# GRU kernel on one core: W_hh's maximum replaced by row sums on ScalarE, up products of the first tiles in a second PSUM bank, output-weight work moved ahead

### Which function is being tuned?

```python
x = x + down(mx(silu(gate(mx(norm(x + proj)))) * up(...)))       # 512 -> 2048 -> 512, weights quantised too
def cell(h, x):                                                   # 256 steps, one after the other
    gi = x @ W_ih + b_ih;  gh = h @ W_hh + b_hh
    r, z = sigmoid(i_r + h_r), sigmoid(i_z + h_z)
    n = tanh(i_n + r * h_n)
    return (1 - z) * n + z * h
out = x + hs @ W.T + bias + experts(hs)                           # top 2 of 16, rank 16
```

### Which lines change?

W_hh's scale is now taken from the largest sum of absolute values along a row of a chunk (ScalarE, one activation for each of four chunks, after each of the last four weight pieces) and no longer from the largest entry. The written-out activations go to an unused tile. Of the 12 up products before the recurrence, 11 go to z's bank; the silu has two buffers, so a gate product of these tiles waits for the silu before it and no longer for `inter`. Each later gate waits for both. The output weights are loaded in slot (-3, 0), and the maximum over them is taken ahead of those over W_ih.

```diff
--- before.py
+++ after.py
@@ -68,6 +68,7 @@
 SCALED = 2.0 ** 13
 LEAST = 2.0 ** -40
 FILLS = 6
+FILL_UPS = 11
 
 
 def count(tile, per_tile, more=0):
@@ -156,7 +157,7 @@
         qxT = sb("qxT", [P, KD, P], BF16)
 
         sg_gs = sb("sg_gs", [P, 2 * D])
-        gs, inter = sg_gs[:, D:2 * D], sb("inter", [P, D])
+        gs, inter = [sg_gs[:, u * D:(u + 1) * D] for u in range(2)], sb("inter", [P, D])
         fam, fe, fe16, finv = (sb(n, [P, D // MXB]) for n in ("fam", "fe", "fe16", "finv"))
         f8, f8c = sb("f8", [P, D], F8), sb("f8c", [P, D], BF16)
         qf = sb("qf", [P, D], BF16)
@@ -212,7 +213,8 @@
         rowm, rows_, rowr = sb("rowm", [1, B]), sb("rows_", [1, B]), sb("rowr", [1, B])
         acol = sb("acol", [P, 1])
 
-        chunk_max, most = sb("chunk_max", [P, KD]), sb("most", [P, 2])
+        chunk_max, row_sums, most = sb("chunk_max", [P, KD]), sb("row_sums", [P, KD]), sb("most", [P, 2])
+        unused = bt[:, :, :].rearrange("p m n -> p (m n)").bitcast(BF16)
         most_all, least, power, inverse = (sb(x, [1, 2]) for x in ("most_all", "least", "power", "inverse"))
         scale_row, scale_row_l, ones_row = sb("scale_row", [1, 4]), sb("scale_row_l", [1, 4]), sb("ones_row", [1, P])
         least_l, product = sb("least_l", [1, 2]), sb("product", [1, 2])
@@ -232,7 +234,7 @@
         x_small, x_row_ok, x_row_mm, x_scale_mm, x_scale_ok, x_hi = (
             sem(x) for x in ("x1_scale_steps", "x1_row_ready", "x1_maxima_in_row", "x1_scale_spread", "x1_scale_ready",
                              "x1T_high_part"))
-        summed = sem("tile_in_block_sums")
+        summed, summed_whh = sem("tile_in_block_sums"), sem("whh_row_sums")
         at_pe, at_act, at_dve, at_pool = sem("att_pe"), sem("att_act"), sem("att_dve"), sem("att_pool")
         w_loaded = [sem(f"w_piece_loaded{u}") for u in range(2)]
         w_small, w_y, w_abs_ok = sem("w_scales"), sem("w_scaled"), sem("w_absolute")
@@ -280,6 +282,10 @@
 
             return turn * 2 + (u + more)
 
+        def up_bank(i):
+
+            return ps_z if i < FILL_UPS else ps_up
+
         def gi_gate(c, gate):
 
             at = (c % 2 * 3 + gate) * D
@@ -380,8 +386,10 @@
                     loads(c)
                 if s == 4 and c + 5 < TILES:
                     load_x_in(c + 5)
+                if (c, s) == (-3, 0):
+                    sp.dma_start(wl[:, 1:KD + 1, :], WL).then_inc(wl_loaded, 16)
                 if c == -3 and s == STEPS - 2:
-                    sp.dma_start(wl[:, 1:KD + 1, :], WL).then_inc(wl_loaded, 16)
+                    sp.wait_ge(summed_whh, KD)
                     for k in range(KD):
                         sp.wait_ge(whh_lo, min(k + 2, KD))
                         sp.dma_start(wih[:, k + 1, :], W_ih[:, k, :]).then_inc(wih_loaded, 16)
@@ -484,8 +492,9 @@
                     nc.scalar.activation(gap_tanh[:, :], gap[:, :], ACT.Tanh, scale=0.5).then_inc(gap_ok, 1)
                 if F and s % 2 == 0:
                     act.wait_ge(gate_mm, count(f, NF, s // 2 + 1))
-                    wait(act, inter_done, count(f, NF, s // 2))
-                    nc.scalar.activation(gs, ps_gate[:, :], ACT.Silu, scale=SHRUNK / W_GREW).then_inc(gs_done, 1)
+                    at = count(f, NF, s // 2)
+                    wait(act, inter_done, at - 1)
+                    nc.scalar.activation(gs[at % 2], ps_gate[:, :], ACT.Silu, scale=SHRUNK / W_GREW).then_inc(gs_done, 1)
                 for t, n, there in ((f, s // 2 - 2, F and s in (4, 6)), (e, s // 2 + 2, E and s in (0, 2))):
                     if there:
                         act.wait_ge(t_mm, count(t, NF, n + 1))
@@ -543,9 +552,17 @@
                     weights(c, s)
                 others(c, s, Q, F, E, I, L)
 
+            def sum_whh(k):
+                act.wait_ge(whh_loaded, 16 * KD)
+                wait(act, summed_whh, k)
+                nc.scalar.activation(unused[:, 0:GATES], wih[:, k, :], ACT.Abs,
+                                     accum_out=row_sums[:, k:k + 1]).then_inc(summed_whh, 1)
+
             for p in range(PIECES):
                 piece(p // 2, p % 2)
                 attention(p - FIRST_HOP)
+                if p >= PIECES - KD:
+                    sum_whh(p - PIECES + KD)
             for s in range(STEPS):
                 slot(-4, s)
             over_tiles(slot)
@@ -641,17 +658,18 @@
 
             def input_weights(c, s):
 
-                at = 2 * KD + 9
+                at = 9 + KD
                 if (c, s) == (-2, 0):
+                    dve.wait_ge(wl_loaded, 16)
+                    dve.wait_ge(most_mm, 1)
+                    v.tensor_reduce(most[:, 1:2], wl[:, 1:KD + 1, :].rearrange("p k n -> p (k n)"), AX_X, ALU.max,
+                                    apply_absolute_value=True).then_inc(most_dve, 1)
                     for k in range(KD):
                         dve.wait_ge(wih_loaded, 16 * KD)
                         v.tensor_reduce(chunk_max[:, k:k + 1], wih[:, k + 1, :], AX_X, ALU.max,
                                         apply_absolute_value=True).then_inc(most_dve, 1)
-                    dve.wait_ge(most_dve, at)
+                    dve.wait_ge(most_dve, at + 1)
                     v.reduce_max(most[:, 0:1], chunk_max[:, :], AX_X).then_inc(most_dve, 1)
-                    dve.wait_ge(wl_loaded, 16)
-                    v.tensor_reduce(most[:, 1:2], wl[:, 1:KD + 1, :].rearrange("p k n -> p (k n)"), AX_X, ALU.max,
-                                    apply_absolute_value=True).then_inc(most_dve, 1)
                 if (c, s) == (-2, 1):
                     dve.wait_ge(most_mm, 2)
                     scales_in_row(s, at + 2, least_l, scale_row_l)
@@ -679,21 +697,17 @@
 
 
                 if s == 0:
-                    for k in range(KD):
-                        dve.wait_ge(whh_loaded, 16 * KD)
-                        v.tensor_reduce(chunk_max[:, k:k + 1], wih[:, k, :], AX_X, ALU.max,
-                                        apply_absolute_value=True).then_inc(most_dve, 1)
-                    dve.wait_ge(most_dve, KD)
-                    v.reduce_max(most[:, 0:1], chunk_max[:, :], AX_X).then_inc(most_dve, 1)
+                    dve.wait_ge(summed_whh, KD)
+                    v.reduce_max(most[:, 0:1], row_sums[:, :], AX_X).then_inc(most_dve, 1)
                     dve.wait_ge(h0_loaded, 16)
                     v.tensor_reduce(most[:, 1:2], h[:, :], AX_X, ALU.max,
                                     apply_absolute_value=True).then_inc(most_dve, 1)
                 if s == 1:
                     dve.wait_ge(most_mm, 1)
-                    scales_in_row(s, KD + 2, least, scale_row)
+                    scales_in_row(s, 2, least, scale_row)
                     v.tensor_tensor(scale_row[:, 2:3], scale_row[:, 0:1], scale_row[:, 1:2],
                                     ALU.mult).then_inc(most_dve, 1)
-                    dve.wait_ge(most_dve, KD + 8)
+                    dve.wait_ge(most_dve, 8)
                     v.reciprocal(scale_row[:, 3:4], scale_row[:, 2:3]).then_inc(most_dve, 1)
                 if s == 3:
                     dve.wait_ge(scale_kept, 1)
@@ -810,7 +824,7 @@
                     if place == 0:
                         dve.wait_ge(gs_done, at + 1)
                         dve.wait_ge(up_mm, at + 1)
-                        v.tensor_tensor(inter[:, :], ps_up[:, :], gs, ALU.mult).then_inc(inter_done, 1)
+                        v.tensor_tensor(inter[:, :], up_bank(at)[:, :], gs[at % 2], ALU.mult).then_inc(inter_done, 1)
                         dve.wait_ge(inter_done, at + 1)
                         mx_max(f_small, inter, fam)
                     if place == 1:
@@ -1108,15 +1122,22 @@
             def gate(f, n):
                 if n == 0:
                     pe.wait_ge(q_ev, count(f, 1, 1))
-                wait(pe, inter_done, count(f, NF, n))
+                i = count(f, NF, n)
+                wait(pe, gs_done, i)
+                if i > FILL_UPS:
+                    pe.wait_ge(inter_done, i)
                 for k in range(KD):
                     last = mm(ps_gate[:, :], qxT[:, k, :], w_ffn(0, n, k), start=k == 0, stop=k == KD - 1)
                 last.then_inc(gate_mm, 1)
 
             def up(f, n):
-                pe.wait_ge(gs_done, count(f, NF, n + 1))
+                i = count(f, NF, n)
+                if i < FILL_UPS:
+                    wait(pe, inter_done, i)
+                else:
+                    pe.wait_ge(gs_done, i + 1)
                 for k in range(KD):
-                    last = mm(ps_up[:, :], qxT[:, k, :], w_ffn(8, n, k), start=k == 0, stop=k == KD - 1)
+                    last = mm(up_bank(i)[:, :], qxT[:, k, :], w_ffn(8, n, k), start=k == 0, stop=k == KD - 1)
                 last.then_inc(up_mm, 1)
 
             def turn_inter(f, n):
@@ -1292,9 +1313,9 @@
 
             def weights_scales(c, s):
 
-                at = (c + 3) * (KD + 9)
+                at = 0 if c == -3 else KD + 9
                 if s == 0:
```

(6 more changed lines are left out.)

### Where does the old version spend its time?

One profiled execution on the slowest core, in us unless ns is written; L12 is line 12 of the kernel. 1 busy time (PEld: TensorE's weight loads), 2 busy tenths in 40 slices (PEclk: granted clock), 3 DMA queues, 4 the chain that ended last, 5 costly groups with the idle time before them and its releaser, 6 DMA issues.

```text
span 1764.1 us, 76340 instructions
## 1 busy us (share of the span) xinstructions
PE 1587.7 (90%) x32908; PEld 1241.4 (70%) x32908; DVE 1445.7 (82%) x5603; ACT 684.1 (39%) x1736; POOL 498.4 (28%) x572
## 2 busy tenths in 40 slices
PE   5533478999999999999999999999999999999986
PEld 2221157787777778777877787878777787778874
DVE  8999878888888888888888888888888888887654
ACT  3332244444334334434443444334344433443331
POOL 5664232222222222222222222222222222221100
PEclk8865689999999999999999999999999999999998
DMA  8631210001101001011110010110000111000000
GB/s 282 215 132 62 96 37 27 9 33 33 33 33 33 30 30 33 33 33 33 33 33 25 17 33 33 33 33 33 33 27 33 33 33 33 27 27 27 22 15 20
DMA packets 35409, 80.10 MB, mean 45 GB/s; under 512 B 4864, under 2 KB 5248, under 8 KB 34688
## 3 DMA queue, kind: packets, MB, share of 16 engines
q1 hardware_dynamic: 34784, 75.03, 12.6%
q10 hardware_dynamic: 288, 0.19, 0.0%
HBM read 58.43 MB, written 16.78 MB: 43 GB/s over the span
## 4 chain that ended last, share of the span: by engine, by line
PE 75%; DVE 21%; issue 2%; ACT 1%; DMA 1%; POOL 0%; DVEq 0%; ACTq 0%; SPq 0%; POOLq 0%
PE ps_rn_turn L1287 23%; PE ps_gi L1180 11%; PE ps_z L1287 10%; PE ps_gate_up L1119 6%; PE ps_down L1137 6%; PE ps_gate_up L1113 4%; PE ps_base L1189 4%; PE ps_base L1233 3%; PE ps_route L1189 3%; DVE gi L579 2%; DVE gi L581 2%; DVE ps_rn_turn L577 2%; DVE ps_gi L561 1%; DVE fe L781 1%; PE ps_rn_turn L1128 1%
## 5 line engine op out<-in xcount | busy, mean ns | idle before, releaser
L1287 PE MATMUL ps_rn_turn<-hT,whh 128*128 128x32 f16 x16320 | 449.1, 176 | 38.2 <-DVE hT L719 38.0
L1287 PEld LDWEIGHTS ps_rn_turn<-hT,whh 128*128 128x128 f16 x16320 | 435.1, 96 | 64.5 <-DVE hT L719 57.1
L1003 POOL TENSOR_TENSOR qf<-f8c,fe 128x512 bf16<-128x512 bf16 x128 | 135.6, 1059 | 892.5 <-DVE f8c L798 872.6
L1180 PE MATMUL ps_gi<-x1T,wih 128*128 128x128 f16 x4608 | 288.6, 219 | 1.2 <-ACT gi L528 1.2
L1180 PEld LDWEIGHTS ps_gi<-x1T,wih 128*128 128x128 f16 x4608 | 270.3, 98 | 25.6 <-issue 1.5
L537 ACT ACTIVATE r_tanh<-r_pre,scale_half 128x64 f32<-128x64 f32 x256 | 89.0, 348 | 461.7 <-DVE r_pre L739 461.7
L1287 PE MATMUL ps_z<-hT,whh 128*128 128x32 f16 x8160 | 243.2, 176 | 0.0
L1287 PEld LDWEIGHTS ps_z<-hT,whh 128*128 128x128 f16 x8160 | 222.7, 96 | 0.0
L528 ACT ACTIVATE gi<-ps_gi,b_i,scale_x 128x128 f32<-128x128 f32 x384 | 144.4, 456 | 183.1 <-PE ps_gi L1180 183.1
L733 DVE TENSOR_TENSOR r_half<-ps_rn_turn,gi 128x64 f32<-128x64 f32 x256 | 56.5, 221 | 139.2 <-PE ps_rn_turn L1287 135.9
L539 ACT ACTIVATE z_tanh<-z_pre,scale_half 128x64 f32<-128x64 f32 x256 | 89.0, 348 | 157.0 <-DVE z_pre L749 157.0
(11 more groups left out here) (196 smaller groups left out, 2591.5 us busy)
## 6 DMA issues: line engine op xcount, KB each, us to landing
wih<-in_x_steps SPq DMA_DIRECT2D x32, 256.0 KB, 4.8
xin<-in_x_steps SPq DMA_DIRECT2D x32, 256.0 KB, 3.8
xres<-in_x_steps SPq DMA_DIRECT2D x32, 256.0 KB, 3.2
x_dram<-x SPq DMA_DIRECT2D x32, 256.0 KB, 2.1
x_in<-x_dram SPq DMA_DIRECT2D x32, 256.0 KB, 2.9
out_rows<-y SPq DMA_DIRECT2D x32, 256.0 KB, 2.0
wst<-in_ffn_w SPq DMA_DIRECT2D x12, 512.0 KB, 3.4
sg_gs<-in_ffn_w SPq DMA_DIRECT2D x12, 512.0 KB, 3.7
```

What stands on the lines that cost most here:

```text
L1003: g.tensor_tensor(blocked(qf[:, :]), blocked(f8c[:, :]), spread(fe16[:, :]), ALU.mult).then_inc(qf_done, 1)
L1180: last = mm(ps_gi[:, j * P:(j + 1) * P], wih_parts[:, k, at:at + P], x1T[:, x, k, :], start=k + w + x == 0, stop=k == KD - 1 and w == 1)
L1287: last = mm(ps[:, (at + j) * 2 * B:(at + j + 1) * 2 * B], whh[:, k, u, gate * D + j * P:gate * D + (j + 1) * P], hx(t)[:, 2 * k:2 * k + 2, ...
```

### How long did it take before?

| what | value |
|---|---|
| time, median of 3 runs | 1763.45 us (1763.01 to 1765.32) |
| the profiled execution: its time, its span | 1765.94 us, 1764.1 us |
| PE, DVE, ACT, POOL busy, share of the span | 90%, 82%, 39%, 28% |
| 159.0 to 189.5 us (the fill, c = -3): PE / DVE busy, granted clock | 19.68 / 26.27 of 30.50 us, 0.59 |
| 189.5 to 203.0 us (first slot of c = -2) | 0.33 / 10.80 of 13.50 us, 0.55 |
| 203.0 to 236.0 us (rest of c = -2) | 20.95 / 25.72 of 33.00 us, 0.67 |
| 236.0 to 262.0 us (c = -1) | 22.85 / 20.58 of 26.00 us, 1.00 |
| 262.0 us to the end (recurrence) | 1456.52 / 1214.57 of 1502.00 us, 0.99 |
| chain that ended last, by engine | PE 75%, DVE 21%, issue 2%, ACT 1%, DMA 1% |

### What was expected?

VectorE's program order was taken to bound the time before the recurrence, TensorE and the loop through the state from c = 0. Gains 1.2 + 2.7 + 0.4 = 4.3 us, less 0.2 us for added waits: 1759.3 us, range 1756.3 to 1762.3.

### Faster or slower?

The edit hardly moved the run time (-0.17%).

| | before | after |
|---|---|---|
| time, median of 20 runs each | 1763.70 us (1762.17 to 1766.72) | 1760.87 us (1759.24 to 1762.65) |
| the profiled execution: time, span | 1765.94, 1764.1 us | 1761.34, 1759.5 us |
| ratio after / before, 95% interval | | 0.9983 [0.9976, 0.9990] |

What follows compares the result with a forecast made beforehand.

Steps and rivals of the forecast that it cites:

- The outcome called likeliest: Whole kernel: faster by over 0.2%, chance 0.60; within 0.2% had 0.34, slower 0.06.
- The forecast of 4.3 us for the fill itself: Before the recurrence: four gains, 1.2 + 2.7 + 0.4 = 4.3 us, the first 1.2 covering two of them.
- That 6.73 us less on VectorE would gain only about 0.6 us: First slot of c = -3: without W_hh's maxima on VectorE, the last sum ends at 157.7; slot starts about 0.6 us earlier.
- That the up product saves the silu's 0.6 us and the second bank nothing more in c = -3: c = -3: first up product skips the silu's 0.60 us; VectorE is otherwise busy, so second bank and buffer add nothing.
- such a gain: Fill, c = -3: denser work may raise the granted clock earlier, giving a microsecond or two more.
- That filling the wait for W_ih gains 2.7 us: Before the recurrence: the output weights' maximum, 3.61 us, fills VectorE's 2.69 us idle for W_ih; gain 2.7 us.
- That freeing the first gate of c = -1 gains 0.4 us: First gate of c = -1: idled 1.02 us for inter, but qxT is ready only at 236.90; gain 0.4 us.
- That the added wait at 116 gates costs 0.2 us: Later gates: one more wait of TensorE at each of 116, set at 0.2 us against the gain.
- the rival that it costs 4.6 us: Later gates: each of 116 waits costs 0.04 us on the critical path, 4.6 us back, 1763.8 us; slower had 0.06.
- the first sentence's: Whole kernel: the change acts only before the recurrence; from c = 0 TensorE and the state loop bound, work unchanged.

### Why was the prediction right, and where it was off?

The stages c = -3, -2 and -1 before the recurrence are called the fill here; `inter` is the product of the silu and the up product, and `qxT` the transposed input of the gate and up products.

The main cause of the result is that VectorE, which sets the pace before the recurrence, no longer waits for W_ih: the maximum over the output weights (3.61 us) now runs while W_ih is loaded, where VectorE had idled 2.69 us. With that order put back alone the kernel took 1763.3 us, 2.5 us more than the changed one's 1760.9. The two smaller causes are the second bank (put back to one, with the fill's gates behind `inter` again: 1762.4 us, 1.6 us more) and the row sums (maxima on VectorE again: 1762.1 us, 1.3 us more). These single figures are differences of medians whose ratios are known to about 0.1% (1.6 us). For the order and for the sums the traces show shifts of the same size at the very instructions: a wait of 2.53 us for W_ih is back, and the product over W_hh's maxima starts 1.05 us later. For the bank they show less, 0.5 us by the end of the maxima, so its 1.6 us are not shown. That the three add up to 5.4 us, nearly twice the gain, has two reasons: such noise, and some 1.6 us that the recurrence gives back (below), whichever part is undone.

The prediction said 1759.3 us within 1756.3 to 1762.3; measured was 1760.9 us against 1763.7, a gain of 2.8 us where 4.1 were forecast. The outcome called likeliest, a gain of over 0.2%, is not what the ratio shows (0.9983, that is 0.17%, with an interval that reaches to 0.9976). The forecast of 4.3 us for the fill itself came out: from the end of the activations' quantisation to the end of VectorE's maxima the kernel before took 51.0 us (two traces), the changed fill 46.7 (three traces), 4.3 us less. That it came out so closely is partly luck, as one term was 0.4 us too small, another 0.4 us too large, and the clock made up for a third. Point by point:

- **That 6.73 us less on VectorE would gain only about 0.6 us** was right in its mechanism and 0.4 us too small. The last sum stands behind ScalarE's copy of the last weight piece, and qxT behind the sum. I had put the sum's cost at about 1.8 us; it took 1.47 + 0.19 us for reading the accumulator. Beyond the 0.5 us by which that execution was ahead already, the product over the maxima starts 1.0 us earlier, and with VectorE's maxima back it starts 1.05 us later. Removing work from the busiest engine gained a seventh of its duration, since another engine's chain to the same point was almost as long.
- **That the up product saves the silu's 0.6 us and the second bank nothing more in c = -3** was near in its number and not in its reason. With the bank put back the first up product begins only 0.22 us later, since TensorE has the small product of the scale to do before it in both kernels. The first inter comes 0.5 us later even so and the fourth 1.2 us, as it then waits 0.63 us for its up product; 0.5 us of that is left when the maxima end. The other part is the clock. After a stretch from 157.0 to 161.9 us in which TensorE was busy 4.41 of 4.90 us, the changed kernel was granted full speed (2.4 GHz) from 161.9 us on; the one with a single bank, busy 4.25 us of the same stretch, had half (1.2 GHz) until 176.4 us, and its first up product took 1.89 us, not 1.60. Every trace with two banks rose between 160.1 and 162.9 us. Of the four with one bank three rose between 176.4 and 180.6 us and one at 161.7, so the bank goes with the early rise and is not its only cause. That one trace, of the kernel before with less maximum, which differs from before only behind this stage, has its fourth inter 0.8 and 1.0 us earlier after the quantisation than before's two others: that is what the early rise is worth there. The prediction had named such a gain as possible and given it no term.
- **That filling the wait for W_ih gains 2.7 us** was right: 2.8 us between the traces of before and after (from the last part of W_hh to the end of the maxima), 2.5 us in the time.
- **That freeing the first gate of c = -1 gains 0.4 us** was wrong. It now starts 0.10 us after qxT is there, not 0.39, but qxT itself came later behind a down product that took 1.65 us and not 1.21, at a lower clock. Nor did the stage gain on the average: from the inter that the first gate waited for to the fourth after it 24.38 us passed in each of the four traces with one bank, and 23.9 to 24.9 us, 24.4 in the mean, in the seven with two.
- **That the added wait at 116 gates costs 0.2 us**, and the rival that it costs 4.6 us: it costs nothing measurable. Without it the kernel took 1760.7 us.
- **The step that failed is the first sentence's: that from c = 0 on the work stays as it was**, so that a gain in the fill is a gain in the time. Two traces of before reach the first new state at 265.1 and 263.3 us, two of the changed kernel at 259.4 and 258.2: 5.4 us earlier on average, more than the 4.3 forecast; 0.9 us of the first pair's 5.7 is a tiny multiply that GpSimd held up in one trace and not in the other, and 0.5 us was there already when the quantisation ended. But the rest took 1498.1 and 1499.0 us before, and 1500.2 and 1500.4 after. Some 1.7 us come back there (1.6 with a third pair of traces, 1498.9 and 1500.2), for which the prediction had no term but 0.2 us for an added wait.

What comes back could be narrowed down, not settled. It isn't a toll on any gain in the fill: with 4.8 us less work on VectorE in one slot (most of one maximum left out) the changed kernel fell by 5.0 us, and the kernel before by 4.8 to 5.4. It isn't the added wait, nor the second silu buffer (with one buffer: 1761.4 us, the rest still 1500.5). Two things are seen. First, tiles 2 to 26 together take 1180.0 us in each of three traces without the change, and 1180.2 to 1180.7 us in those with any part of it that have no stretch at half clock there. That is 0.3 us for the changed kernel. The extra sits in a few single steps, in which VectorE starts nothing though all it needs is there. They are the same steps in both traces of the changed kernel and in the five others with the row sums, and other ones in all traces of before and in the one with VectorE's maxima: they go with the build, not with the execution. The chain of waits in tile 16 of the changed kernel:

```profile
1036.72 0.13 DVE zh L777
1036.85 0.01 issue
1036.86 0.02 DVEq L779
1036.88 0.40 issue
1037.28 0.24 DVE zn L780
```

Before has one of that kind too, in tile 15:

```profile
984.04 0.04 DVE z_pre L749
984.07 0.40 issue
984.47 0.24 DVE rn L754
```

Second, TensorE's clock falls to half for 3.4 us at one place or another of the recurrence. In the changed kernel's first trace that hits tile 17, which takes 49.06 us, where the second trace has 47.53 (47.18 and one of the steps above); in the trace with one silu buffer it hits the same tile (49.13 us). The windows at that place, of the changed kernel, of the one with one buffer, and of the kernel before:

```profile
1076.70:1080.10 3.40, 3.40 (x20) 1.43 (x17) 3.02 (x13) 1.04 (x3) 1.14 (x1) 0.50 0.00 0
```

```profile
1077.50:1080.50 3.00, 3.00 (x21) 1.30 (x18) 2.68 (x12) 1.04 (x3) 1.18 (x1) 0.53 0.00 0
```

```profile
1077.50:1080.50 3.00, 2.64 (x37) 2.00 (x33) 2.73 (x13) 1.71 (x5) 0.71 (x1) 1.00 0.00 0
```

In the changed kernel's second trace and in the one with less maximum such a stretch falls into tile 29, which takes 41.7 us, where the first trace has 40.1. So each costs 1.5 to 1.6 us, and in both traces of the changed kernel the one stretch and the 0.3 us of the steps are about all that came back. Between 320 and 1700 us none of the three traces without the change has one, and five of the eight with it have. It is not the whole account: three traces with parts of the change have no such stretch, and their rest is still 1499.6 to 1500.7 us. Whether the stretches are the change's doing or chance, eleven traces don't say.

### What carries over to other kernels?

Look for a wait on a transfer in the engine that sets the pace, and move independent work of that engine into it: here an order of two statements was worth more (2.5 us) than 6.7 us of work taken off the same engine (1.3 us). When work moves to another engine, follow that engine's own chain to the point where both meet; the gain is the distance between the two chains. And compare a profile's own time with the median before a difference of two spans is read as the gain: here 4.6 us of span were 2.8 us of time.

### What did the runs show of the hardware?

- A one-element multiply on VectorE took 0.15 us or 1.05 us, depending on whether a GpSimd multiply had begun ahead of it. In before GpSimd's multiply of 512 columns began 0.01 us ahead of it, and VectorE ended with it:

```profile
206.08 1.05 POOL L1003 TENSOR_TENSOR qf<-f8c,fe 128x512 bf16<-128x512 bf16 x1 [16.92 <-PE ps_rn_turn L1128]
206.09 1.05 DVE L664 TENSOR_TENSOR scale_row_l<-scale_row_l,scale_row 1x1 f32<-1x1 f32 x1
```

In after both began at 201.28, and VectorE passed:

```profile
201.28 1.07 POOL L1017 TENSOR_TENSOR qf<-f8c,fe 128x512 bf16<-128x512 bf16 x1 [14.13 <-PE ps_rn_turn L1149]
201.28 0.15 DVE L682 TENSOR_TENSOR scale_row_l<-scale_row_l,scale_row 1x1 f32<-1x1 f32 x1
```

  In the trace of before with less maximum VectorE's began 0.17 us behind GpSimd's 1.05 us, took 0.89 and so ended with it. It is 0.9 us of the fill in one trace of the changed kernel and not in the next (1.05 us there). The listed starts alone don't tell who passes: with VectorE's maxima back the multiply is listed 0.01 us behind GpSimd's and took 0.15 us. The Trainium skill, page "SBUF — State Buffer", section "Who interferes with whom", says that a VectorE instruction with two SBUF inputs and a GpSimd instruction that reads SBUF exclude each other, and that the one which issues second is blocked until the first is done. The trace agrees, with 1.05 us for an instruction of 0.15.
- Single steps of the recurrence take about 0.35 us more, at the same steps in both traces of the changed kernel, and at other steps (0.2 to 0.3 us) in both of before. The profile names no releaser for it (the 0.40 us of issue above).
- An absolute sum along 1536 columns cost ScalarE 1.47 us and another 0.19 us to read the accumulator, a maximum over the same columns VectorE 1.68 us (a quarter of the 6.73 for four in a row).
- A stretch of 3.4 us at half clock in the recurrence made its tile of 8 steps 1.5 to 1.6 us longer (49.06 us for 47.53, 41.70 for 40.14).
